# Attention block on eight cores: the second score quarter of the next token tile is queued ahead of the current tile's closing steps

## The chip, the cores and the metric

The kernel runs on all 8 cores of one Trainium2 chip as one program. Each core computes half of the tokens of one of four batch entries; there is no traffic between cores. The metric is the device time of the slowest core, in microseconds. Every row shown is of core 1, which was the slowest in the profiled execution.

## What is computed

Layer normalization, an attention-like block, a second layer normalization and a gated feed-forward block, on x of 4 x 4096 x 1024:

```python
# inside: attention block on xn = layernorm(x)
s = einsum('bni,oi->bno', xn, W_spin) + b_spin
mean_field = mean(s, axis=1)
global_influence = mean_field @ W_global.T
energy_fields = einsum('bnd,od->bno', s, W_J)
scores = einsum('bnd,bmd->bnm', energy_fields, s) / 32
affinities = softmax(scores, axis=-1)
local_field = einsum('bnm,bmd->bnd', affinities, s)
attn = tanh(beta * (s + global_influence + local_field))
x = x + layernorm(attn)
# feed-forward on layernorm(x), hidden size 3072, integer weights / 127
h = silu(gate) * up
x = x + layernorm(h @ w_down.T)
```

## The kernel before, in words

Each engine has its own list of instructions, written in program order by hand; counters (semaphores `st` for TensorE, `sv` for VectorE, `ss` for ScalarE) tie them together. Each engine works its list in order, so the order of the lists is the schedule. The stages follow one another: the projection s of all 4096 tokens (lines 167 to 291), the energies of the core's own 2048 tokens (lines 327 to 407), the attention (lines 431 to 655), the residual and second normalization (lines 685 to 817), the two halves of the feed-forward (lines 878 to 1060). The change is in the attention stage alone.

The attention stage treats 16 tiles `qt` of 128 own tokens. The 4096 keys are cut into four quarters `qi` of 1024. For one quarter:

- `c_scq`: TensorE makes the 128x1024 scores into one of three PSUM slots of `ps_q`, 16 matmuls (L443). It waits until the exponential three quarters earlier has read the slot.
- `c_fvq`: VectorE takes the row maximum of the quarter (`qm4`, L462) and scales it to the bias of the exponential (`biasq`, L466).
- `c_fexp`: ScalarE writes exp(scores/32 - maximum) to `P_sb` and its row sum to `rsq` (L487).
- `c_fptr`: ScalarE issues the DMA that transposes the quarter of `P_sb` into `PT_sb` (L506).

After the fourth quarter of a tile, VectorE takes the maximum over the four quarters and the differences (`m_col` L531, `dcol` L535), ScalarE makes the four correction factors (`cfac`, L545), VectorE multiplies the four transposed quarters with them (`PT_sb` L560), and TensorE makes the product with s in 64 matmuls (`ps_pv2`, L592), 16 for each quarter. In what follows this product is called the PV product. The closing steps of a tile read the product: VectorE scales it and adds the global term (`tmp1`, L610), adds s (`tmp2`, L615), ScalarE takes tanh (`attn_wb`, L628) and issues the store of it (L649), and VectorE takes the statistics of the result (L637, L638, L642). Since `c_inv32` and such end in digits, the profile prints them without.

Quarter 0 of tile `qt`+1 is worked ahead: its score matmuls are queued ahead of the PV product of `qt`, its maximum ahead of the closing steps on VectorE, its exponential and transpose ahead of tanh on ScalarE. Quarters 1, 2 and 3 of a tile are queued on all engines behind the closing steps of the tile before. `P_sb` has one buffer, `PT_sb`, `qm4`, `biasq` and `cfac` have two, `ps_pv2` has one.

Of the kernel before, what the change touches and what calls it, by code (L numbers as in the profile page):

```python
# [35 lines left out]
def build_program():  # L36
# [17 lines left out]
    with ctx:  # L54
# [18 lines left out]
        def vinc(sem, instr, k=1):  # L73
            instr.then_inc(sem.h, k)
            sem.n += k
            return sem.n
# [16 lines left out]
        def s_add(fn):  # L93
            sdefer.append(fn)
# [336 lines left out]
        def c_scq(qt, qi):  # L431
            qg = 4 * qt + qi
            slot = qg % 3
            w_slot = rec.get(("expg", qg - 3), 0)

            def ftsq(t, qt=qt, qi=qi, slot=slot, w_slot=w_slot):
                if qt == 0 and qi == 0:
                    t.wait_ge(sv.h, sv_energy)
                if w_slot:
                    t.wait_ge(ss.h, w_slot)  # L440
                for half in range(2):
                    for j in range(KC):
                        i = t.matmul(  # L443
                            ps_q[:, slot, half * 512:(half + 1) * 512],
                            energyT[:, j, qt * P:(qt + 1) * P],
                            s_FM[:, j, qi * 1024 + half * 512:
                                 qi * 1024 + (half + 1) * 512],
                            start=(j == 0), stop=(j == KC - 1))
                vinc(st, i)
            block.tensor(ftsq)  # L450
            rec[("scq", qt, qi)] = st.n

        def c_fvq(qt, qi):
            qg = 4 * qt + qi
            slot = qg % 3
            cp = qt % 2

            def fvq(v, qt=qt, qi=qi, slot=slot, cp=cp):
                v.wait_ge(st.h, rec[("scq", qt, qi)])
                if qi == 0 and qt >= 1:  # L460
                    v.wait_ge(ss.h, rec[("expq", qt - 1, 3)])
                i = v.reduce_max(out=qm4[:, cp, qi:qi + 1],  # L462
                                 in_=ps_q[:, slot, :], axis=AX.X)
                vinc(sv, i)
                v.wait_ge(sv.h, sv.n)
                i = v.tensor_scalar_mul(out=biasq[:, cp, qi:qi + 1],  # L466
                                        in0=qm4[:, cp, qi:qi + 1],
                                        scalar1=-INV32)
                vinc(sv, i)
            block.vector(fvq)  # L470
            rec[("qmaxb", qt, qi)] = sv.n

        def c_fexp(qt, qi):
            qg = 4 * qt + qi
            slot = qg % 3
            cp = qt % 2

            def fexp(s, qt=qt, qi=qi, slot=slot, cp=cp,
                     wv=rec[("qmaxb", qt, qi)],
                     wtr=rec.get(("ptr", qt - 1, qi), 0),  # L480
                     wrs=rec.get(("rsfix", qt - 1), 0)):
                s.wait_ge(sv.h, wv)
                if wtr:
                    s.wait_ge(wtr[0].h, wtr[1])
                if qi == 0 and wrs:
                    s.wait_ge(sv.h, wrs)
                s.activation(out=P_sb[:, qi * 1024:(qi + 1) * 1024],  # L487
                             in_=ps_q[:, slot, :], func=AF.Exp,
                             bias=biasq[:, cp, qi:qi + 1], scale=c_inv32[:],
                             accum_out=rsq[:, cp, qi:qi + 1]).then_inc(ss.h, 1)  # L490
            s_add(fexp)
            ss.n += 1
            rec[("expq", qt, qi)] = ss.n
            rec[("expg", 4 * qt + qi)] = ss.n

        def c_fptr(qt, qi):
            par = qt % 2
            sem = ptx[qi]
            w_pv = rec.get(("pvb", qt - 2, qi), 0)

            def fptr(s, qt=qt, qi=qi, par=par, sem=sem, w_pv=w_pv,
                     wss=rec[("expq", qt, qi)]):
                s.wait_ge(ss.h, wss)
                if w_pv:
                    s.wait_ge(st.h, w_pv)
                s.dma_start_transpose(  # L506
                    out=PT_sb[:, par, qi * 1024:(qi + 1) * 1024]
                    .rearrange("p (j q) -> p j q", j=8),
                    in_=P_sb[:, qi * 1024:(qi + 1) * 1024]
                    ).then_inc(sem.h, 16)  # L510
            s_add(fptr)
            sem.n += 16
            rec[("ptr", qt, qi)] = (sem, sem.n)

        def c_quarter(qt, qi):
            c_scq(qt, qi)
            c_fvq(qt, qi)
            c_fexp(qt, qi)
            c_fptr(qt, qi)

        c_quarter(0, 0)
        for qt in range(NT_OWN):
            par = qt % 2
            cp = qt % 2
            for qi in (1, 2, 3):
                c_quarter(qt, qi)

            def fvc(v, qt=qt, cp=cp, wcf=rec.get(("cfac", qt - 2), 0)):
# [72 lines left out]
            if qt + 1 < NT_OWN:  # L601
                c_fexp(qt + 1, 0)
                c_fptr(qt + 1, 0)

            def fv4(v, qt=qt, par=par):
                v.wait_ge(st.h, rec[("pv", qt)])
                v.wait_ge(sv.h, rec[("rsfix", qt)])
                if qt == 0:
                    v.wait_ge(sv.h, sv_gbc)
                i = v.scalar_tensor_tensor(  # L610
                    out=tmp1[:], in0=ps_pv2[:], scalar=rinv[:, qt:qt + 1],
                    in1=g_bc[:], op0=ALU.mult, op1=ALU.add)
                vinc(sv, i)
                v.wait_ge(sv.h, sv.n)
                i = v.tensor_tensor(out=tmp2[:], in0=tmp1[:],  # L615
                                    in1=s_tok[:, qt, :], op=ALU.add)
                vinc(sv, i)
# [463 lines left out]
def _get_nc():  # L1081
    global _NC_CACHE
    if _NC_CACHE is None:
        _NC_CACHE = build_program()
    return _NC_CACHE
# [44 lines left out]
```

## Time and profile before

| what | us |
|---|---|
| median of 3 runs | 1458.52 |
| lowest and highest run | 1452.59, 1558.11 |
| the profiled execution | 1454.24 |
| its span, slowest core | 1452.7 |
| its span, fastest core | 1429.1 |
| attention stage on core 1, first score matmul to last PV matmul | 321.9 to 825.7 |

The span runs from the first to the last instruction of a core. Busy times are of one engine; a PE that is busy is not always at its full clock, and the granted clock stands beside it, 1.00 for 2.4 GHz and 0.50 for 1.2 GHz.

### The profile page before, as it was taken

Reading aid. Unit: us, or ns where it says so; the run is one execution under the profiler, and the core shown is the slowest. Engines: PE = TensorE matmul, PEld = TensorE weight load, DVE = VectorE, ACT = ScalarE, POOL = GpSimd, SP = SyncE. Lnnn points to the kernel's source line nnn. Section 1 sums busy time; section 2 is a strip of 40 time slices with the busy share of each in tenths; the row PEclk is TensorE's granted clock in tenths of the full one; section 3 lists DMA queues with packets and bytes.
Section 4 is the critical chain, followed back from the end, with each engine's and each line's share of the span. In section 5 each row is a group of like instructions: output and inputs, shape, how many; then the busy total and the mean of one; then the engine's idle time right before and its main releaser. Section 6 shows DMA issues by size and latency. Waiting matters only on the chain.

```text
span 1452.7 us, 14357 instructions; the slowest of 8 cores (1429.1 to 1452.7 us)
## 1 busy us (share of the span) xinstructions
PE 1171.7 (81%) x5202; PEld 507.3 (35%) x5202; DVE 528.3 (36%) x867; ACT 222.5 (15%) x359; POOL 48.9 (3%) x60
## 2 busy tenths in 40 slices
PE   1778783979988999989999500099999999999997
PEld 0222231424434444434444200044444444444443
DVE  2343330963434334433334266512112122134343
ACT  0222120002222112222112100011111111100000
POOL 0000000000000000000000000101111111000000
PEclk9999897989999999999999855599999999999999
DMA  7886767001122211221211188753553636323332
GB/s 160 165 183 158 153 138 136 9 0 37 45 50 44 44 37 44 47 48 38 43 37 44 46 312 245 149 72 30 65 65 31 88 35 81 30 69 106 99 105 87
DMA packets 226421, 122.61 MB, mean 84 GB/s; under 512 B 203824, under 2 KB 203824, under 8 KB 226352
## 3 DMA queue, kind: packets, MB, share of 16 engines
q10 hardware_dynamic: 156672, 50.35, 17.0%
q0 software_dynamic: 56208, 25.17, 14.2%
q1 hardware_dynamic: 13472, 46.17, 10.3%
q8 instruction: 42, 0.69, 0.2%
q14 instruction: 27, 0.22, 0.1%
HBM read 88.12 MB, written 20.97 MB: 75 GB/s over the span
## 4 chain that ended last, share of the span: by engine, by line
PE 64%; DVE 10%; DMA 10%; ACT 7%; ACTq 5%; issue 3%; DVEq 0%; SPq 0%; POOL 0%; POOLq 0%
PE ps_pv L592 16%; PE ps_g L897 12%; PE ps_d L1001 11%; PE ps_u L908 11%; PE ps_s L247 6%; DMA xnT_sb<-xn_bf 5%; PE ps_e L343 4%; ACT P_sb L487 4%; ACTq L506 4%; PE ps_q L443 2%; DVE tmp L610 1%; DVE qm L462 1%; DMA xs<-x 1%; DVE tmp L615 1%; ACT attn_wb L628 1%
## 5 line engine op out<-in xcount | busy, mean ns | idle before, releaser
L592 PE MATMUL ps_pv<-s_tok,PT_sb 128*128 128x512 bf16 x1024 | 232.2, 389 | 48.8 <-DVE PT_sb L560 48.8
L897 PE MATMUL ps_g<-xn2T,wg_sb 128*128 128x512 bf16 x768 | 171.8, 382 | 117.4 <-DMA wu_sb<-wuT 117.4
L443 PE MATMUL ps_q<-s_FM,energyT 128*128 128x512 bf16 x1024 | 225.3, 381 | 0.9 <-DVE g_bc L402 0.9
L908 PE MATMUL ps_u<-xn2T,wu_sb 128*128 128x512 bf16 x768 | 169.7, 379 | 0.0
L931 DVE SCALAR_TENSOR_TENSOR h_act<-silu_b,ps_u 128x512 bf16<-128x512 f32 x96 | 66.0, 687 | 280.9 <-PE ps_u L908 280.9
L1001 PE MATMUL ps_d<-wdT_sb,h_act 128*128 128x512 bf16 x768 | 165.9, 379 | 1.0 <-DVE h_act L931 1.0
L592 PEld LDWEIGHTS ps_pv<-s_tok,PT_sb 128*128 128x128 bf16 x1024 | 101.1, 100 | 179.9 <-issue 67.5
L897 PEld LDWEIGHTS ps_g<-xn2T,wg_sb 128*128 128x128 bf16 x768 | 75.6, 98 | 209.9 <-issue 120.8
L443 PEld LDWEIGHTS ps_q<-s_FM,energyT 128*128 128x128 bf16 x1024 | 100.6, 98 | 123.0 <-issue 3.5
L247 PE MATMUL ps_s<-wspT_sb,xnT_sb 128*128 128x512 bf16 x512 | 133.4, 407 | 0.0
L1001 PEld LDWEIGHTS ps_d<-wdT_sb,h_act 128*128 128x128 bf16 x768 | 75.1, 98 | 91.9 <-issue 1.5
L908 PEld LDWEIGHTS ps_u<-xn2T,wu_sb 128*128 128x128 bf16 x768 | 75.2, 98 | 90.6
L487 ACT ACTIVATE P_sb<-ps_q,biasq,c_inv 128x1024 bf16<-128x1024 f32 x64 | 77.1, 1204 | 165.8 <-DVE biasq L466 117.7
L922 ACT ACTIVATE silu_b<-ps_g 128x512 f32<-128x512 f32 x96 | 57.3, 597 | 269.6 <-DVE h_act L931 154.8
L462 DVE TENSOR_REDUCE qm<-ps_q 128x1 f32<-128x1024 f32 x64 | 78.0, 1218 | 39.9 <-PE ps_q L443 39.5
L610 DVE SCALAR_TENSOR_TENSOR tmp<-ps_pv,rinv,g_bc 128x1024 f32<-128x1024 f32 x16 | 20.5, 1284 | 181.4 <-PE ps_pv L592 181.4
L243 PE MATMUL ps_s<-b_row,ones_row 1*128 1x512 bf16 x64 | 26.2, 410 | 73.5 <-DMA xnT_sb<-xn_bf 71.2
L343 PE MATMUL ps_e<-s_FM,wjT_sb 128*128 128x512 bf16 x256 | 58.1, 386 | 22.6 <-DMA wjT_sb<-wjT 21.9
L247 PEld LDWEIGHTS ps_s<-wspT_sb,xnT_sb 128*128 128x128 bf16 x512 | 47.2, 102 | 69.1 <-issue 29.1
L858 POOL DMA_DIRECT2D wg_sb<-wgT x24 | 21.1, 879 | 973.5 <-DMA xn2T<-xn_bf 702.8
L258 ACT CAST s_tok<-ps_s 128x1024 bf16<-128x1024 f32 x32 | 32.4, 1012 | 124.8 <-PE ps_s L247 122.0
L560 DVE TENSOR_SCALAR PT_sb<-PT_sb,cfac 128x1024 bf16<-128x1024 bf16 x64 | 28.2, 483 | 60.4 <-ACT cfac L545 56.6
(69 smaller groups left out, 481.8 us busy)
## 6 DMA issues: line engine op xcount, KB each, us to landing
xs<-x SPq DMA_DIRECT2D x16, 1024.0 KB, 6.3
xs<-x SPq DMA_DIRECT2D x4, 2048.0 KB, 14.1
x_sc<-x_buf ACTq DMA_DIRECT2D x16, 512.0 KB, 3.6
xs<-x_sc SPq DMA_DIRECT2D x16, 512.0 KB, 4.6
out<-out_b SPq DMA_DIRECT2D x16, 512.0 KB, 5.4
wg_sb<-wgT POOLq DMA_DIRECT2D x24, 256.0 KB, 5.2
wu_sb<-wuT POOLq DMA_DIRECT2D x24, 256.0 KB, 6.0
wdT_sb<-wdT POOLq DMA_DIRECT2D x4, 1536.0 KB, 13.8
```

Source lines behind the costliest of these rows:

```text
L247: i = t.matmul(ps_s[:, par, nb * 512:(nb + 1) * 512], xnT_sb[:, par, j * P:(j + 1) * P], wspT_sb[:, j, nb * 512:(nb + 1) * 512], start=Fal ...
L343: i = t.matmul(ps_e[:, slot, :], wjT_sb[:, j, m * P:(m + 1) * P], s_FM[:, j, tb * 512:(tb + 1) * 512], start=(j == 0), stop=(j == KC - 1))
L443: i = t.matmul(ps_q[:, slot, half * 512:(half + 1) * 512], energyT[:, j, qt * P:(qt + 1) * P], s_FM[:, j, qi * 1024 + half * 512: qi * 102 ...
L462: i = v.reduce_max(out=qm4[:, cp, qi:qi + 1], in_=ps_q[:, slot, :], axis=AX.X)
L487: s.activation(out=P_sb[:, qi * 1024:(qi + 1) * 1024], in_=ps_q[:, slot, :], func=AF.Exp, bias=biasq[:, cp, qi:qi + 1], scale=c_inv32[:], ...
L506: s.dma_start_transpose(out=PT_sb[:, par, qi * 1024:(qi + 1) * 1024] .rearrange("p (j q) -> p j q", j=8), in_=P_sb[:, qi * 1024:(qi + 1) * ...
L592: i = t.matmul(ps_pv2[:, nb * 512:(nb + 1) * 512], PT_sb[:, par, cb * P:(cb + 1) * P], s_tok[:, cb, nb * 512:(nb + 1) * 512], start=(cb == ...
L897: i = t.matmul(ps_g[:, tb, :], wg_sb[:, par, j, :], xn2T[:, j, tb * 512:(tb + 1) * 512], start=(j == 0), stop=(j == KC - 1))
L908: i = t.matmul(ps_u[:, tb, :], wu_sb[:, par, j, :], xn2T[:, j, tb * 512:(tb + 1) * 512], start=(j == 0), stop=(j == KC - 1))
L922: s.activation(out=silu_b[:, tb % 2, :], in_=ps_g[:, tb, :], func=AF.Silu).then_inc(ss.h, 1)
L931: i = v.scalar_tensor_tensor(out=h_act[:, hb, tb * 512:(tb + 1) * 512], in0=silu_b[:, tb % 2, :], scalar=INV127, in1=ps_u[:, tb, :], op0=A ...
L1001: i = t.matmul(ps_d[:, par, nb * 512:(nb + 1) * 512], h_act[:, cb, t_i * P:(t_i + 1) * P], wdT_sb[:, cb, nb * 512:(nb + 1) * 512], start=( ...
```

## The change

Quarter 1 is treated like quarter 0 on VectorE and ScalarE: it is emitted once before the loop for tile 0, and at the end of the part that works ahead for tile `qt`+1. The loop over a tile's own quarters begins with quarter 2.

```diff
         c_quarter(0, 0)
+        c_quarter(0, 1)
         for qt in range(NT_OWN):
             par = qt % 2
             cp = qt % 2
-            for qi in (1, 2, 3):
+            for qi in (2, 3):
                 c_quarter(qt, qi)
...
             if qt + 1 < NT_OWN:
                 c_fexp(qt + 1, 0)
                 c_fptr(qt + 1, 0)
+                c_scq(qt + 1, 1)
+                c_fvq(qt + 1, 1)
+                c_fexp(qt + 1, 1)
+                c_fptr(qt + 1, 1)
```

VectorE's list after the maximum of the next tile's quarter 0, up to the next tile's quarter 2. Before:

```order
L618 UNCONDITIONAL_BRANCH
L610 SCALAR_TENSOR_TENSOR tmp1<-ps_pv2,rinv,g_bc 128x1024
L615 TENSOR_TENSOR tmp2<-tmp1,s_tok 128x1024
L644 UNCONDITIONAL_BRANCH
L637 BN_STATS st6c<-attn_wb 128x6
L638 BN_STATS st6c<-attn_wb 128x6
L642 BN_AGGR mv2_all<-st6c 128x2
L470 UNCONDITIONAL_BRANCH
L462 TENSOR_REDUCE qm4<-ps_q 128x1
L466 TENSOR_SCALAR biasq<-qm4 128x1
L470 UNCONDITIONAL_BRANCH
L462 TENSOR_REDUCE qm4<-ps_q 128x1
```

The same place after the change (lines behind L521 have moved by one, behind L604 by five):

```order
L470 UNCONDITIONAL_BRANCH
L462 TENSOR_REDUCE qm4<-ps_q 128x1
L466 TENSOR_SCALAR biasq<-qm4 128x1
L623 UNCONDITIONAL_BRANCH
L615 SCALAR_TENSOR_TENSOR tmp1<-ps_pv2,rinv,g_bc 128x1024
L620 TENSOR_TENSOR tmp2<-tmp1,s_tok 128x1024
L649 UNCONDITIONAL_BRANCH
L642 BN_STATS st6c<-attn_wb 128x6
L643 BN_STATS st6c<-attn_wb 128x6
L647 BN_AGGR mv2_all<-st6c 128x2
L470 UNCONDITIONAL_BRANCH
L462 TENSOR_REDUCE qm4<-ps_q 128x1
```

The maximum of quarter 1 and its bias have moved from behind the five closing steps to ahead of them; the maximum of quarter 2 is now the first behind them.

ScalarE's list from the correction factors of one tile to those of the next. Before:

```order
L545 ACTIVATE cfac<-dcol 128x4
L487 ACTIVATE P_sb,rsq<-ps_q,biasq,c_inv32 128x1024
L506 DMA_TRANSPOSE PT_sb<-P_sb 128x8x128
L628 ACTIVATE attn_wb<-tmp2,beta_sb 128x1024
L649 DMA attn_sc<-attn_wb 128x1024
L487 ACTIVATE P_sb,rsq<-ps_q,biasq,c_inv32 128x1024
L506 DMA_TRANSPOSE PT_sb<-P_sb 128x8x128
L487 ACTIVATE P_sb,rsq<-ps_q,biasq,c_inv32 128x1024
L506 DMA_TRANSPOSE PT_sb<-P_sb 128x8x128
L487 ACTIVATE P_sb,rsq<-ps_q,biasq,c_inv32 128x1024
L506 DMA_TRANSPOSE PT_sb<-P_sb 128x8x128
L545 ACTIVATE cfac<-dcol 128x4
```

After:

```order
L546 ACTIVATE cfac<-dcol 128x4
L487 ACTIVATE P_sb,rsq<-ps_q,biasq,c_inv32 128x1024
L506 DMA_TRANSPOSE PT_sb<-P_sb 128x8x128
L487 ACTIVATE P_sb,rsq<-ps_q,biasq,c_inv32 128x1024
L506 DMA_TRANSPOSE PT_sb<-P_sb 128x8x128
L633 ACTIVATE attn_wb<-tmp2,beta_sb 128x1024
L654 DMA attn_sc<-attn_wb 128x1024
L487 ACTIVATE P_sb,rsq<-ps_q,biasq,c_inv32 128x1024
L506 DMA_TRANSPOSE PT_sb<-P_sb 128x8x128
L487 ACTIVATE P_sb,rsq<-ps_q,biasq,c_inv32 128x1024
L506 DMA_TRANSPOSE PT_sb<-P_sb 128x8x128
L546 ACTIVATE cfac<-dcol 128x4
```

One exponential and one transpose, those of quarter 1, have moved from behind tanh to ahead of it. TensorE's list is the same in both kernels: the PV product of a tile, then quarters 1, 2 and 3 of the next tile, then quarter 0 of the one after. The change reaches 15 of the 16 tiles, all but the first, which has no closing steps ahead of it.

## Rows read from the trace of the kernel before

**Rows 1.** The page's part 4: the chain that ended last.

```profile
PE 64%; DVE 10%; DMA 10%; ACT 7%; ACTq 5%; issue 3%; DVEq 0%; SPq 0%; POOL 0%; POOLq 0%
```

**Rows 2.** The waits of TensorE: for whom, us in total, times, longest.

```profile
PE ps_pv L592 <- DVE PT_sb L560: 48.8, 16, 6.3
```

**Rows 3.** Timeline of one tile: start, us, engine, line, operation, in brackets idle before.

```profile
450.75 13.98 PE L443 MATMUL ps_q<-s_FM,energyT 128*128 128x512 bf16 x64
451.09 1.28 DVE L610 SCALAR_TENSOR_TENSOR tmp<-ps_pv,rinv,g_bc 128x1024 f32<-128x1024 f32 x1 [10.69 <-PE ps_pv L592]
452.48 1.23 DVE L615 TENSOR_TENSOR tmp<-tmp,s_tok 128x1024 f32<-128x1024 f32 x1
453.86 1.15 ACT L628 ACTIVATE attn_wb<-tmp,beta_sb 128x1024 bf16<-128x1024 f32 x1 [11.96 <-DVE tmp L615]
455.08 0.34 ACTq L649 DMA_DIRECT2D attn_sc<-attn_wb  x1
455.11 0.69 DVE L637 BATCH_NORM_STATS2 st6c<-attn_wb 128x6 f32<-128x512 bf16 x1 [1.40 <-ACT attn_wb L628]
...
456.62 1.20 DVE L462 TENSOR_REDUCE qm<-ps_q 128x1 f32<-128x1024 f32 x1
457.93 0.15 DVE L466 TENSOR_SCALAR biasq<-qm 128x1 f32<-128x1 f32 x1
458.03 1.22 DVE L462 TENSOR_REDUCE qm<-ps_q 128x1 f32<-128x1024 f32 x1
458.23 1.20 ACT L487 ACTIVATE P_sb<-ps_q,biasq,c_inv 128x1024 bf16<-128x1024 f32 x1 [3.23 <-DVE biasq L466]
...
459.65 1.23 ACTq L506 DMA_TRANSPOSE PT_sb<-P_sb  x1
461.05 1.21 ACT L487 ACTIVATE P_sb<-ps_q,biasq,c_inv 128x1024 bf16<-128x1024 f32 x1 [1.52 <-issue]
461.38 1.22 DVE L462 TENSOR_REDUCE qm<-ps_q 128x1 f32<-128x1024 f32 x1 [1.87 <-PE ps_q L443]
...
462.71 0.15 DVE L466 TENSOR_SCALAR biasq<-qm 128x1 f32<-128x1 f32 x1
...
463.87 1.20 ACT L487 ACTIVATE P_sb<-ps_q,biasq,c_inv 128x1024 bf16<-128x1024 f32 x1 [1.53 <-DVE dcol L535]
...
465.30 1.23 ACTq L506 DMA_TRANSPOSE PT_sb<-P_sb  x1
466.63 0.21 ACT L545 ACTIVATE cfac<-dcol 128x4 f32<-128x4 f32 x1 [1.47 <-issue]
466.94 1.28 DVE L560 TENSOR_SCALAR PT_sb<-PT_sb,cfac 128x1024 bf16<-128x1024 bf16 x3 [3.57 <-ACT cfac L545]
...
467.57 13.97 PE L592 MATMUL ps_pv<-s_tok,PT_sb 128*128 128x512 bf16 x64 [2.85 <-DVE PT_sb L560]
```

**Rows 4.** Timeline of TensorE: the four late PV products that took over 14 us.

```profile
651.34 15.26 PE L592 MATMUL ps_pv<-s_tok,PT_sb 128*128 128x512 bf16 x64 [2.83 <-DVE PT_sb L560]
...
683.55 15.66 PE L592 MATMUL ps_pv<-s_tok,PT_sb 128*128 128x512 bf16 x64 [3.14 <-DVE PT_sb L560]
...
715.87 15.42 PE L592 MATMUL ps_pv<-s_tok,PT_sb 128*128 128x512 bf16 x64 [2.85 <-DVE PT_sb L560]
...
809.21 16.52 PE L592 MATMUL ps_pv<-s_tok,PT_sb 128*128 128x512 bf16 x64 [6.31 <-DVE PT_sb L560]
```

**Rows 5.** Stretches: us, busy PE, PEld, DVE, ACT, POOL, granted clock, DMA, GB/s.

```profile
467.57:469.57 2.00, 2.00 (x10) 0.93 (x11) 1.53 (x6) 0.00 (x0) 0.00 (x0) 1.00 0.12 27
...
809.21:811.21 2.00, 2.00 (x5) 0.69 (x6) 1.52 (x6) 0.00 (x0) 0.00 (x0) 0.50 0.09 17
...
107.93:109.93 2.00, 2.00 (x5) 0.64 (x6) 1.90 (x4) 0.00 (x0) 0.00 (x0) 0.50 0.60 132
```

**Rows 6.** Timeline of TensorE in the projection stage: a gap of 5 us.

```profile
107.93 0.58 PE L243 MATMUL ps_s<-b_row,ones_row 1*128 1x512 bf16 x1 [5.01 <-DMA xnT_sb<-xn_bf]
```

## The prediction

> **What bounds the kernel now.** I read the page's chain first. It runs through TensorE for 64% of the span, and through VectorE, ScalarE and ScalarE's issues for 10, 7 and 5% [rows 1]. The change touches only the attention stage, so I then asked where TensorE waits there. It waits for one thing: the PV product waits for the transposed quarters that VectorE has multiplied with the correction factors, 48.8 us in 16 waits [rows 2]. Fourteen of these are of 2.8 to 3.2 us, as [rows 3, 4] show, the first is shorter, and the last is 6.31 us because no quarter 0 of a next tile stands in front of it.
>
> What sets that wait is seen in the timeline of one tile [rows 3]. Count from the tile's first score matmul at 450.75; I call this the tile's start. TensorE needs 13.98 us for its 64 score matmuls and would then be ready, but the PV product starts at 467.57, 16.82 us after the tile's start. Follow the other two engines. VectorE begins the closing steps of the tile before at 451.09 and, with tanh on ScalarE in between, gets to the maximum of quarter 1 only at 456.62, although its scores were there long before: 16 of 64 matmuls are 3.5 us, so they ended near 454.2. From then on ScalarE is a chain without slack: exponential 458.23, transpose issue 459.65, exponential 461.05, issue 462.47, exponential 463.87, issue 465.30, factors 466.63, then VectorE's multiplication 466.94 and the PV product 467.57. The third exponential could have begun at about 463.01, which is 0.30 after its bias at 462.71 (the lag that the first one shows, 457.93 to 458.23), but it comes at 463.87, since ScalarE is late by 0.86 us. So the wait has two reasons: VectorE's closing steps delay quarter 1, and ScalarE has three exponentials and three issues to get through behind that.
>
> **The change, part by part.** Nothing is added or removed: the same instructions run, in the same order on TensorE. Two steps on VectorE (maximum and bias of quarter 1) and two on ScalarE (its exponential and its transpose issue) move ahead of the closing steps. Moving the exponential off the end of ScalarE's chain is worth up to 0.86 us per tile. But VectorE works its list in order, and quarter 1's scores exist only 3.5 us after the PV product ends. What is queued behind that new wait is tmp1, tmp2, tanh (through tmp2), the statistics, and then quarter 2. So the closing steps, which VectorE did in the time when it had nothing else to do, now stand between quarter 1 and quarter 2.
>
> I lay out the new tile with lags from [rows 3] only, all in us from the tile's start:
> - Maximum of quarter 1: quarter 3's was taken 10.63 after the tile's start, when 48 matmuls were done; 32 matmuls earlier is 6.91 less (two quarters of 3.45 us), so 3.72. Bias: 1.31 later (456.62 to 457.93), 5.03.
> - tmp1 follows 0.10 behind the bias (457.93 to 458.03), 5.13. tmp2 is 1.39 later, 6.52, and tanh could go 1.38 later, 7.90.
> - ScalarE: exponential of quarter 1 at 5.33 (0.30 after the bias), its issue 1.42 later at 6.75, and ScalarE is free for the next 1.40 later, 8.15. Tanh starts at the later of 7.90 and 8.15: 8.15.
> - The statistics start 1.25 after tanh does, 9.40, and the next maximum 1.51 after them (455.11 to 456.62): quarter 2's maximum at 10.91. Its scores were ready at about 7.2.
> - Bias of quarter 2 at 12.22, maximum of quarter 3 at 12.32. Exponential of quarter 2 at 12.52, issue 13.94, exponential of quarter 3 at 15.34 (its bias, 12.32 + 1.33 = 13.65, is no longer what it waits for), issue 16.77, factors 1.33 later at 18.10, VectorE's multiplication 0.31 later at 18.41, PV product 0.63 later: 19.04.
>
> Before it was 16.82. Each tile's PV product starts 2.22 us later, and nothing else takes that up, since the next tile starts when the product ends. One way to see the sum: quarter 2's maximum was at 458.03, or 7.28, and is now at 10.91, 3.63 later; one exponential and issue less on ScalarE (2.82 from 458.23 to 461.05) sets in against that only in part, since the second exponential was already 1.4 us late before (its bias at 458.03 + 1.33 = 459.36 would have allowed 459.66). Over 15 tiles that is 15 x 2.22 = 33.3 us. The store of attn_wb moves too; its issue is 0.34 us and stands right behind tanh as before, long before the exponential of quarter 2 at 12.52, so I cost it at nothing. The transposes keep their distance to the multiplication or gain some. The late tmp1 frees the one buffer of the product at about 6.4, and it is not written again before 19.04, so this costs nothing either.
>
> The second term is TensorE's clock. The gap in front of a PV product grows from 2.85 to 2.85 + 2.22 = 5.07 us. After a gap of 2.85 the clock mostly stays at 1.00, that is 2.4 GHz [rows 5]; only three of the fourteen middle products began or ran partly at 0.50, 1.2 GHz, and took 15.26, 15.66 and 15.42 in place of 13.97 [rows 4], which is 1.29, 1.69 and 1.45 more, 4.4 in sum. After the gap of 6.31 the clock was 0.50 and the product took 16.52, 2.55 more [rows 4, 5]. After the gap of 5.01 in the projection stage the clock was 0.50 as well, and the first matmul took 0.58 [rows 5, 6]. A gap of 5.07 is beside these two, so I expect a fall in every tile. The price of one lies between nothing (if the clock stays) and 2.55; I take 1.48, the mean of the three middle ones, because they are falls in the same steady stream, and keep 2.55 as the upper end. Fourteen tiles pay (the last one pays already): 14 x 1.48 = 20.7, less the 4.4 that the kernel before pays: 16.3 us.
>
> The Trainium skill has a rule for this, in TensorE: Matmul & The Clock Gate, section HAM oscillation: a loop whose every round leaves the array idle for long enough starts every round at the lower clock and pays for it each time. The rows at 809 and 107.93 agree; no row shows it for a round of this loop. By that rule all 14 fall, without it the clock term would be between -4.4 and nothing.
>
> Sum: 33.3 + 16.3 = 49.6 us on the profiled execution's 1454.24: 1503.8, rounded to 1504. The median of the runs shown is 1458.52, 4.3 above this execution, so the same change on it would be 1508; that is inside the range.
>
> **The rivals.**
> - The clock stays up. For it: eleven of fourteen gaps of about 2.85 did no harm. Against: the two nearest rows on the far side, 5.01 and 6.31. Time: 1454.24 + 33.3 = 1487.5, or 1483.1 if the three present falls vanish too.
> - Each fall costs as much as the last tile's. For it: the gap of 5.07 is nearer to 6.31 than to 2.85. Time: 14 x 2.55 = 35.7, less 4.4, plus 33.3, is 64.6: 1518.8.
> - Not slower: ScalarE's relief decides. If the closing steps got past quarter 1 on VectorE, or were hidden beside its scores, quarter 3's bias would be what the chain waits for, the third exponential would start 0.86 earlier, and 15 tiles would gain 12.9: 1441.3. The point from which it decides is the start of quarter 2's maximum. From it to the PV product I count 19.04 - 10.91 = 8.13 us, so the change breaks even if that maximum starts 16.82 - 8.13 = 8.69 after the tile's start, and loses beyond. My layout has 10.91, and the closing steps and the waits between them fill VectorE's list for 5.9 us behind the bias at 5.03. Against this rival stands that no row of [rows 3] shows VectorE out of its order. The skill's page on the clock gate also says, in its table of the engine (queue depth), that ScalarE and VectorE take their queues strictly in order; by it this rival falls away.
> - The change does nothing: TensorE's list is the same, so it could be that the quarters' steps only trade places. For it there would have to be slack between quarter 1 and the end of the tile, and [rows 3] shows none beyond 0.86. Time: 1454.
>
> **How the numbers follow.** My forecast (delay and a fall per tile) has 0.67, the clock that stays 0.10, the heavy falls 0.14, the relief 0.07, no effect 0.02. The range for 8 in 10 leaves out the last two and part of the ends: 1486 to 1519. A measurement tells about 2% from no change, 29 us. The forecast and the heavy falls are slower by more, and about half of the rival in which the clock stays, which comes out at 1483 to 1488, right at 2%: 0.67 + 0.14 + 0.05 = 0.86. Within 2%: the other half, the no-effect case and most of the relief, 0.05 + 0.02 + 0.06 = 0.13. Faster by over 2%: 0.01, since even the relief gives 0.9%.
>
> **What would show it.** In the changed kernel's timeline of a middle tile: quarter 1's maximum 3.7 us after the tile's start and not 5.9; tmp1 right behind it at about 5.1; tanh behind the transpose issue at 8.15; quarter 2's maximum at 10.9; the PV product at 19.0. TensorE's wait for the multiplied quarters should rise from 48.8 us by 33, to about 82. The middle PV products should take about 15.4 us with a granted clock of 0.50 at their start, and the stage's mean clock should fall. I am wrong in the first term if quarter 2's maximum comes before 8.7, and in the second if the middle products stay at 13.97 or go to 16.5. A longer time in any other stage would have no place in this account.

## The result and the profile after

The changed kernel takes 1508.0 us (median) where the kernel before took 1454.9 in runs beside it: ratio 1.038, 95% interval 1.036 to 1.041. The medians are over all runs, while the ratios here and below leave out the executions that fell into a slower state, so they are not the quotient of the medians. The changed kernel is slower by 53 us by the medians and 56 by the ratio, inside the range and 4 us above the predicted time. The profiled execution's slowest core is now core 2, with a span of 1514.9 us.

The page's chain that ended last, of the changed kernel:

```profile
PE 65%; DMA 10%; DVE 9%; ACT 7%; ACTq 6%; issue 3%; DVEq 0%; SPq 0%; POOL 0%; POOLq 0%
```

It reads almost like [rows 1]: shares over the whole span hide a loss of 4% that sits in one stage. The waits of TensorE show it, the line that answers to [rows 2]:

```profile
PE ps_pv L593 <- DVE PT_sb L561: 82.8, 16, 8.6
```

48.8 us have become 82.8, that is 34.0 more; on core 1, the core of [rows 2], they have become 82.3, 33.5 more. The rest is in how long the PV products take. TensorE's group of them on the page of the changed kernel (busy us, mean ns of one, idle before):

```profile
L593 PE MATMUL ps_pv<-s_tok,PT_sb 128*128 128x512 bf16 x1024 | 253.0, 413 | 82.8 <-DVE PT_sb L561 82.8
```

Before, the same 1024 matmuls were busy for 232.2 us at 389 ns (this is core 2 against core 1). One tile in the middle, the timeline that answers to [rows 3]:

```profile
502.26 13.98 PE L443 MATMUL ps_q<-s_FM,energyT 128*128 128x512 bf16 x64
505.99 1.22 DVE L462 TENSOR_REDUCE qm<-ps_q 128x1 f32<-128x1024 f32 x1 [17.04 <-PE ps_q L443]
507.31 0.15 DVE L466 TENSOR_SCALAR biasq<-qm 128x1 f32<-128x1 f32 x1
507.49 1.28 DVE L615 SCALAR_TENSOR_TENSOR tmp<-ps_pv,rinv,g_bc 128x1024 f32<-128x1024 f32 x1
...
509.04 1.25 ACTq L506 DMA_TRANSPOSE PT_sb<-P_sb  x1
510.45 1.15 ACT L633 ACTIVATE attn_wb<-tmp,beta_sb 128x1024 bf16<-128x1024 f32 x1 [1.53 <-DVE tmp L620]
...
513.21 1.20 DVE L462 TENSOR_REDUCE qm<-ps_q 128x1 f32<-128x1024 f32 x1
...
514.82 1.20 ACT L487 ACTIVATE P_sb<-ps_q,biasq,c_inv 128x1024 bf16<-128x1024 f32 x1 [3.23 <-DVE biasq L466]
...
517.67 1.20 ACT L487 ACTIVATE P_sb<-ps_q,biasq,c_inv 128x1024 bf16<-128x1024 f32 x1 [1.56 <-issue]
...
520.45 0.20 ACT L546 ACTIVATE cfac<-dcol 128x4 f32<-128x4 f32 x1 [1.48 <-issue]
520.76 1.28 DVE L561 TENSOR_SCALAR PT_sb<-PT_sb,cfac 128x1024 bf16<-128x1024 bf16 x3 [4.15 <-ACT cfac L546]
521.39 16.05 PE L593 MATMUL ps_pv<-s_tok,PT_sb 128*128 128x512 bf16 x64 [5.15 <-DVE PT_sb L561]
```

Two things are to be seen. The bracket of the first maximum says that VectorE sat idle for 17.04 us until TensorE had made quarter 1's scores. In [rows 3] the bracket of tmp1 says 10.69: VectorE used the moment at which the PV product ended, and now it lets 3.5 us of the most crowded part of the tile pass. And tmp1 has no bracket at all: the product that it reads had ended when the tile started, and it stood behind quarter 1's maximum and bias for the 5.2 us since.

Three of TensorE's PV products, and the first 6 us of the second of them in stretches of 2 us (the granted clock is the third number from the end), answer to [rows 4, 5]:

```profile
451.29 15.27 PE L593 MATMUL ps_pv<-s_tok,PT_sb 128*128 128x512 bf16 x64 [5.13 <-DVE PT_sb L561]
...
485.51 16.92 PE L593 MATMUL ps_pv<-s_tok,PT_sb 128*128 128x512 bf16 x64 [5.13 <-DVE PT_sb L561]
...
869.55 16.05 PE L593 MATMUL ps_pv<-s_tok,PT_sb 128*128 128x512 bf16 x64 [8.60 <-DVE PT_sb L561]
```

```profile
485.51:487.51 2.00, 2.00 (x5) 0.71 (x6) 1.57 (x7) 0.00 (x0) 0.00 (x0) 0.50 0.10 19
487.51:489.51 2.00, 2.00 (x6) 0.76 (x5) 1.33 (x2) 0.36 (x1) 0.00 (x0) 0.50 0.00 0
489.51:491.51 2.00, 2.00 (x6) 0.68 (x5) 0.00 (x0) 0.94 (x2) 0.00 (x0) 0.50 0.00 0
```

The middle products are the 14 between the first tile's and the last tile's. On this core all 14 now start at 1.2 GHz (clock 0.50). I call a product that starts or partly runs at 1.2 GHz a fall. The product at 485.51 spends at least 6 us there: 17 matmuls in three stretches of 2 us, where the stretch at 467.57 of before held 10 in one.

To keep the attention stage apart from the other stages, whose length differs by a few us from core to core and from execution to execution, I use one measure below: from the start of the stage's first score matmul to the start of its very last PV matmul, the 64th of the sixteenth product, mean of the eight cores of the profiled execution. It is 501.9 us before and 556.9 after: 55.0 more, against about 55 in the ratio. The time ahead of the stage (312.5 and 316.1) and behind it (627.5 and 627.7) has no part in the loss: ahead of it the code is the same in all kernels, and the eight others below have 309.9 to 316.2.

### The profile page after: what moved, and what is told of

Its sections match the earlier page's. It is cut to its first block, busy times and chain, and to the rows that moved or that the text cites. A ratio compares the mean times of both kernels' runs of the same rounds, so it can differ in the third digit from the quotient of the medians.

```text
span 1514.9 us, 14357 instructions; the slowest of 8 cores (1487.3 to 1514.9 us)
## 1 busy us (share of the span) xinstructions
PE 1192.5 (79%) x5202; PEld 512.3 (34%) x5202; DVE 528.4 (35%) x867; ACT 222.5 (15%) x359; POOL 48.9 (3%) x60
## 4 chain that ended last, share of the span: by engine, by line
PE 65%; DMA 10%; DVE 9%; ACT 7%; ACTq 6%; issue 3%; DVEq 0%; SPq 0%; POOL 0%; POOLq 0%
PE ps_pv L593 17%; PE ps_g L902 11%; PE ps_d L1006 11%; PE ps_u L913 11%; DMA xnT_sb<-xn_bf 5%; PE ps_s L247 5%; PE ps_q L443 5%; ACT P_sb L487 4%; PE ps_e L343 4%; ACTq L506 4%; DVE qm L462 3%; DMA xn2T<-xn_bf 2%; DMA xs<-x 1%; ACT attn_wb L633 1%; DMA wjT_sb<-wjT 1%
## 5 line engine op out<-in xcount | busy, mean ns | idle before, releaser
L593 PE MATMUL ps_pv<-s_tok,PT_sb 128*128 128x512 bf16 x1024 | 253.0, 413 | 82.8 <-DVE PT_sb L561 82.8
L593 PEld LDWEIGHTS ps_pv<-s_tok,PT_sb 128*128 128x128 bf16 x1024 | 106.2, 105 | 229.7 <-issue 129.3
L343 PEld LDWEIGHTS ps_e<-s_FM,wjT_sb 128*128 128x128 bf16 x256 | 25.1, 100 | 58.2 <-issue 31.3
```

The source lines that it names most:

```text
L343: i = t.matmul(ps_e[:, slot, :], wjT_sb[:, j, m * P:(m + 1) * P], s_FM[:, j, tb * 512:(tb + 1) * 512], start=(j == 0), stop=(j == KC - 1))
L593: i = t.matmul(ps_pv2[:, nb * 512:(nb + 1) * 512], PT_sb[:, par, cb * P:(cb + 1) * P], s_tok[:, cb, nb * 512:(nb + 1) * 512], start=(cb == ...
```

## The experiments

Eight more kernels. The stage column is the measure just named. The falls are those of the 14 middle PV products of a core, and the last column is what they add over 13.97 us each; both are ranges over the six cores whose matmuls all stand in the records. "Filled" is explained with e3.

| kernel | ratio | 95% interval | stage us | gap of a middle tile us | middle falls per core | us that they add |
|---|---|---|---|---|---|---|
| before | 1 | | 501.9 | 2.85 | 0 to 3 | 0 to 4.5 |
| changed | 1.038 | 1.036 to 1.041 | 556.9 | 5.1 | 14 | 24.3 to 25.8 |
| e1 | 1.040 | 1.036 to 1.043 | 555.1 | 4.3 + 0.6 | 14 | 21.6 to 24.5 |
| e2 | 1.000 | 0.998 to 1.001 | 496.9 | 2.0 | 6 to 8 | 10.1 to 13.4 |
| e3 | 1.021 | 1.019 to 1.024 | 532.3 | 5.1, filled but for 1.1 | 0 | 0 |
| e4 | 1.051 | 1.048 to 1.055 | 574.2 | 5.7 | 14 | 30.8 to 32.1 |
| e5 | 0.988 | 0.985 to 0.991 | 484.1 | 2.0, filled but for 0.7 | 0 | 0 |
| e6 | 0.969 | 0.966 to 0.973 | 458.5 | 0.4 | 0 | 0 |
| e7 | 0.981 | 0.977 to 0.985 | 472.5 | 1.3 | 0 | 0 |
| e8 | 0.998 | 0.995 to 1.002 | 497.6 | 2.85, filled but for 1.1 | 0 | 0 |

**Which engine's order costs: e1.** Only VectorE's half of the change; ScalarE keeps the order of before. Against the changed kernel:

```diff
                 c_scq(qt + 1, 1)
                 c_fvq(qt + 1, 1)
-                c_fexp(qt + 1, 1)
-                c_fptr(qt + 1, 1)
...
             rec[("attn_dma", qt)] = (dsm[qt % 2], dsm[qt % 2].n)
+            if qt + 1 < NT_OWN:
+                c_fexp(qt + 1, 1)
+                c_fptr(qt + 1, 1)
```

> Only the VectorE half of the change: the maximum of quarter 1 ahead of the closing steps, its exponential and transpose issue behind tanh as before. Theory (VectorE's order makes the loss): closing steps still start at 5.1 us after the tile's start, quarter 2's maximum at 10.7, PV product at 18.9, so 15 x 2.06 = 31 us later plus falls of the clock for 21: ratio to before about 1.036, nearly that of the full change (1.038). Rival (ScalarE's order, tanh behind one more exponential and issue, makes the loss): ratio about 1.00.

Measured: 1.040, with the changed kernel's 1.038 inside its interval. VectorE's order alone makes the whole loss; that ScalarE has tanh behind one more exponential adds nothing that can be measured, as the layout had it (tanh at 7.90 or at 8.15). One tile of e1:

```profile
501.22 3.61 PE L443 MATMUL ps_q<-s_FM,energyT 128*128 128x512 bf16 x16 [0.64 <-ACT P_sb L487]
...
509.13 15.26 PE L593 MATMUL ps_pv<-s_tok,PT_sb 128*128 128x512 bf16 x64 [4.30 <-DVE PT_sb L561]
```

The tile starts at 490.06, so the product comes 19.07 after it (expected 18.9). The bracket of the first line is a wait that I had not expected: with its exponential late, quarter 1 holds its PSUM slot until the next tile's quarter 0 needs it. It splits the gap in two, 0.64 and 4.30, and does not delay the product, which waits for VectorE anyway.

**Which closing steps cost: e2.** Quarter 1's maximum goes between tmp2 and the statistics, its exponential behind tanh and the store. Against the changed kernel:

```diff
+            if qt + 1 < NT_OWN:
+                c_scq(qt + 1, 1)
+                c_fvq(qt + 1, 1)
             def fv5(v, qt=qt, par=par):
...
             rec[("attn_dma", qt)] = (dsm[qt % 2], dsm[qt % 2].n)
+            if qt + 1 < NT_OWN:
+                c_fexp(qt + 1, 1)
+                c_fptr(qt + 1, 1)
```

The four lines that the change put ahead of the closing steps are taken out. On VectorE, e2 differs from e1 in one thing only: tmp1 and tmp2 stand ahead of quarter 1's maximum and not behind it.

> Quarter 1's maximum stands between tmp2 and the statistics, its exponential right behind tanh and the store. Theory (what counts is that tmp1 and tmp2 run while VectorE would wait for quarter 1's scores): quarter 1's maximum at 3.7, quarter 2's at 7.2, PV product at 16.0, which is 0.87 earlier than before; 15 tiles give 13 us, and with a gap of 2.0 us the three clock falls of before go: 1437 us, ratio 0.988. Rival (any step that puts a closing step behind quarter 1 costs): ratio above 1.00.

Measured: 1.000, neither of the two. The timeline of TensorE tells which part held:

```profile
492.16 13.97 PE L593 MATMUL ps_pv<-s_tok,PT_sb 128*128 128x512 bf16 x64 [2.00 <-DVE PT_sb L561]
505.97 13.98 PE L443 MATMUL ps_q<-s_FM,energyT 128*128 128x512 bf16 x64
521.95 15.66 PE L593 MATMUL ps_pv<-s_tok,PT_sb 128*128 128x512 bf16 x64 [2.01 <-DVE PT_sb L561]
```

The product starts 15.98 us after the tile's start, where 16.0 was expected: the schedule gained its 0.85 us per tile. What bounds it now is seen in VectorE's line for quarter 3 of that tile:

```profile
516.60 1.23 DVE L462 TENSOR_REDUCE qm<-ps_q 128x1 f32<-128x1024 f32 x1 [1.97 <-PE ps_q L443]
```

VectorE reaches quarter 3 early and waits 1.97 us for its scores, at 10.63 after the tile's start as in [rows 3]; the third exponential comes 0.86 us earlier than before, and what is left of the gap, 2.0 us, is the chain behind those scores. But every second product or so takes 15.66 instead of 13.97, although the gap in front of it is shorter than before's. I had expected the falls to vanish with a shorter gap, and they became more: 6 to 8 of 14 per core. The stage shows the balance, 501.9 to 496.9; the total time shows no difference.

**The two terms apart: e3, e5, e8.** TensorE is given matmuls in the time in which it would wait. They go into the PSUM slot that quarter 1 of the next tile overwrites, so the result does not change. 18 in the changed kernel (e3), 6 in e2 (e5), 8 in the kernel before (e8). Only the idle time is filled, and 0.7 to 1.1 us of it stay. The edit of e3, against the changed kernel:

```diff
+                if bq == 0 and qt + 1 < NT_OWN:
+                    def fill(t, qt=qt, w=rec[("expq", qt, 2)]):
+                        t.wait_ge(ss.h, w)
+                        for r in range(18):
+                            t.matmul(ps_q[:, (4 * qt + 5) % 3, 0:512],
+                                     energyT[:, 0, 0:P], s_FM[:, 0, 0:512],
+                                     start=True, stop=True)
+                    block.tensor(fill)
                 def ftv(t, qt=qt, bq=bq, par=par):
```

> The changed kernel with 18 matmuls more ahead of each PV product but the last, in the time in which TensorE would wait (their result is overwritten by the next scores). Theory (two terms, delay and clock): PV products at 13.97 us each with the clock at 1.00, their start still 19.1 us after the tile's start; only the delay of about 34 us less the 4.4 that before loses by its own falls remains: ratio about 1.020. Rival (the long PV products come from something else, such as the operands arriving late): they stay at 15.3 to 16.9 and the ratio stays at 1.038 or rises by the added matmuls.

> The kernel of e2 with 6 matmuls more in each gap of 2.0 us. Theory (e2's 13 us of schedule were given back by falls of the clock in seven of its fourteen middle PV products): all PV products but the first and last at 13.97, gap with work in it, ratio about 0.988. Rival (e2's gain was lost elsewhere, outside the attention stage): PV products at 13.97 and the ratio still about 1.00.

> The kernel before with 8 matmuls more in each gap of 2.85 us. Theory (the clock term of before is small, about 4 us on a core): ratio 0.994 to 1.000, the middle PV products all at 13.97 and their start still 16.8 us after the tile's start. Rival (before loses as much to the clock as the changed kernel does): ratio 0.985.

e3 measured 1.021. Its tile from the timeline of TensorE, and the clock at its product's start:

```profile
485.90 13.98 PE L443 MATMUL ps_q<-s_FM,energyT 128*128 128x512 bf16 x64
499.89 4.04 PE L592 MATMUL ps_q<-s_FM,energyT 128*128 128x512 bf16 x18
504.99 13.97 PE L602 MATMUL ps_pv<-s_tok,PT_sb 128*128 128x512 bf16 x64 [1.06 <-DVE PT_sb L561]
```

```profile
504.99:506.99 2.00, 2.00 (x10) 0.94 (x11) 1.52 (x6) 0.00 (x0) 0.00 (x0) 1.00 0.11 25
```

The product starts 19.09 us after the tile's start, as late as in the changed kernel (19.13), and takes 13.97 at a clock of 1.00. So the long products are the clock's doing, and the loss can be taken apart. The table has the differences from the kernel before, means of the eight cores, rounded one by one; "later" is the sum over tiles of how much later after its tile's start the product starts.

| us against before | products later, tiles 2 to 16 | first tile's product later | middle falls | falls of the first and last product | stage |
|---|---|---|---|---|---|
| changed | 33.4 | 0.3 | 22.8 | -1.5 | 55.0 |
| e3 | 33.4 | 1.7 | -2.1 | -2.6 | 30.4 |
| e2 | -13.2 | 0.1 | 9.4 | -1.3 | -5.0 |
| e5 | -13.2 | 0.1 | -2.2 | -2.6 | -17.8 |
| e8 | 0.1 | 0.2 | -2.1 | -2.5 | -4.3 |

The delay is the same with and without the falls: 33.4 us, 2.23 for each of 15 tiles. With the gaps filled the stage is 24.6 us shorter than in the changed kernel, and 25.0 of that are the middle falls. The first tile's gap is only 2.2 us, so that there 18 matmuls of 4.04 us delay the product. Before has 2.2 us of middle falls (mean of the cores) and 1.7 of the first product, which the fills take away; the last product has no fill in any kernel, and what its fall adds changes from kernel to kernel without a pattern that shows.

e5 measured 0.988, just what e2 had been expected to reach: its products start 15.98 us after the tile's start and none of the middle ones falls. (In e5's text I wrote seven falls of fourteen; on the profiled core of e2 it was six.) e8 measured 0.998, with 1 inside its interval: its products start 16.84 after the tile's start, the falls of before are gone, and the stage is 4.3 us shorter. For the kernel before, the clock's part in these gaps is worth hardly anything.

**A second point for the layout: e4.** Quarter 2 is moved ahead of the closing steps like quarter 1. Against the changed kernel:

```diff
         c_quarter(0, 1)
+        c_quarter(0, 2)
...
-            for qi in (2, 3):
+            for qi in (3,):
...
                 c_fptr(qt + 1, 1)
+                c_scq(qt + 1, 2)
+                c_fvq(qt + 1, 2)
+                c_fexp(qt + 1, 2)
+                c_fptr(qt + 1, 2)
```

> Quarters 1 and 2 both ahead of the closing steps. Theory (the layout of lags): closing steps start at 8.6, quarter 3's maximum at 14.4, PV product at 19.7, so 2.84 later than before in 15 tiles, 43 us, plus falls of about 21: ratio about 1.044. Rival (each quarter put ahead costs what the first did, 2.3 us per tile): PV product at 21.4, ratio about 1.06.

Measured: 1.051, between the two ratios, but the schedule is the theory's:

```profile
495.00 13.98 PE L443 MATMUL ps_q<-s_FM,energyT 128*128 128x512 bf16 x64
514.71 16.78 PE L594 MATMUL ps_pv<-s_tok,PT_sb 128*128 128x512 bf16 x64 [5.73 <-DVE PT_sb L562]
...
551.03 15.70 PE L594 MATMUL ps_pv<-s_tok,PT_sb 128*128 128x512 bf16 x64 [5.73 <-DVE PT_sb L562]
```

The product comes 19.71 after the tile's start (19.7 expected, 21.4 by the rival). What I missed is the clock again: the products alternate between about 15.7 and 16.8, and the middle ones cost 31 to 32 us on a core, 29 more than before's own, where I had put in about 21. The delay is 43.2 us in the 15 tiles, where I had 43.

**A version that beats both: e7 and e6.** e7 is the kernel before with the correction factors made ahead of quarter 3's transpose issue, e6 is e2 with the same edit. The edit of e7, against before:

```diff
-            for qi in (1, 2, 3):
-                c_quarter(qt, qi)
+            c_quarter(qt, 1)
+            c_quarter(qt, 2)
+            c_scq(qt, 3)
+            c_fvq(qt, 3)
+            c_fexp(qt, 3)
...
             rec[("cfac", qt)] = ss.n
+            c_fptr(qt, 3)
```

> The kernel before, with the factors ahead of quarter 3's transpose issue and nothing else. Theory: PV product at 15.4 instead of 16.8, 16 x 1.4 = 22 us; falls of the clock after gaps of 1.45 us can go either way: ratio 0.980 to 0.990. Rival (the end of the tile is not bound by ScalarE's list): ratio 1.00.

> The kernel of e2, and the correction factors made on ScalarE ahead of quarter 3's transpose issue. Theory: the factors come 1.4 us earlier, the PV product 14.6 us after the tile's start, gap 0.6 us, no fall of the clock: 15 x 2.2 = 33 us and the 4.4 of the falls of before, ratio about 0.972. Rival (quarter 3's transpose, now issued 0.3 us later, or the multiplication becomes what the product waits for): product not before 15.5, ratio above 0.985.

e7 measured 0.981, inside its 0.980 to 0.990. One tile of it:

```profile
504.14 13.98 PE L443 MATMUL ps_q<-s_FM,energyT 128*128 128x512 bf16 x64
519.40 13.97 PE L596 MATMUL ps_pv<-s_tok,PT_sb 128*128 128x512 bf16 x64 [1.29 <-DVE PT_sb L564]
```

The product starts 15.26 us after the tile's start (15.4 expected), and none of the middle ones falls. e6 measured 0.969 (0.972 expected), 1413.5 us in the median. One tile of e6:

```profile
496.73 13.98 PE L443 MATMUL ps_q<-s_FM,energyT 128*128 128x512 bf16 x64
...
510.20 0.19 ACT L548 ACTIVATE cfac<-dcol 128x4 f32<-128x4 f32 x1
510.43 1.25 ACTq L506 DMA_TRANSPOSE PT_sb<-P_sb  x1
...
511.13 13.97 PE L596 MATMUL ps_pv<-s_tok,PT_sb 128*128 128x512 bf16 x64 [0.42 <-DVE PT_sb L564]
...
513.56 0.49 DVE L564 TENSOR_SCALAR PT_sb<-PT_sb,cfac 128x1024 bf16<-128x1024 bf16 x1 [1.78 <-DMA PT_sb<-P_sb]
```

The factors are made before the issue, the product starts 14.40 after the tile's start (14.6 expected), and TensorE waits 0.42 us. The last quarter's transpose is now late for VectorE (1.78 of waiting), but TensorE needs it only after three quarters of the product, some 10 us behind its start, so this wait costs nothing.

## Why the prediction was right

**What bounds the stage.** Right. The wait of the PV product for the multiplied quarters rose by 33.4 us in the 15 tiles that the change reaches (mean of the cores), where the text had 33.3.

**The layout of lags.** Right, to 0.1 us at every step. Forecast and measured, from the tile's start: quarter 1's maximum 3.72 and 3.73, tmp1 5.13 and 5.23, tanh 8.15 and 8.19, quarter 2's maximum 10.91 and 10.95, exponential of quarter 3 15.34 and 15.41, PV product 19.04 and 19.13. The differences come to 0.09 us on this core. Part of that is the core: core 2's gaps were longer than core 1's by 0.04 us before, and the delay against before is 2.23 per tile, forecast 2.22. The 3.45 us that the text takes for a quarter's scores stands in no row shown there. The timelines bear it out: 64 matmuls take 13.98 us and 18 take 4.04, so 16 more take 3.46. e1 shows that VectorE's order alone makes the loss, and e2, which differs from e1 on VectorE only in having tmp1 and tmp2 ahead of quarter 1's maximum, that it is their position. e2 and e4 came out at 15.98 and 19.71, as laid out.

**The break-even point.** The text put it at 8.69 us for quarter 2's maximum, from the lags behind it. It was not tried as such; in e2, with that maximum at 7.17, the product came earlier than before and in the change, at 10.95, later, which is one on either side of it. The fixed distance of 8.13 us from that maximum to the product holds only where ScalarE's list behind it is what bounds; in e2 it is 8.81, because there quarter 3's scores bound it.

**The clock.** The mechanism was right and is shown by e3: all 14 middle products fell, and none did with the gap filled. The rule of the Trainium skill, TensorE: Matmul & The Clock Gate, section HAM oscillation, that a loop with long idle stretches starts each round at the lower clock, agrees here: 14 of 14 rounds, 25.0 us of stage time. The size was put too low, in the term "I take 1.48, the mean of the three middle ones": on the profiled core the fourteen take 25.8 us more, 1.84 each, where the text had 20.7. Three readings were too few for a price that ran from 1.3 to 3.0 here; three of core 2's fourteen took 16.9 us, beyond the 16.5 that the text had named as a sign of being wrong, and the others 15.3 to 16.1. The credit taken off for before's own falls, 4.4, was that of one core; the mean over the cores is 2.2. So the clock term is 25.0 - 2.2 = 22.8 in place of 16.3, 6.5 more. The falls of the first and last product, which the text left as they were, took 1.5 less than before, and the delay came to 0.4 more with the first tile. Together that is the 5.4 us by which 49.6 fell short of the stage's 55.0. The other end, 2.55 for each, was too high as a mean. That the 1.5 us stand against the 6.5 and made the miss smaller is chance.

**The rivals.** That the clock stays up is out (14 of 14 fell). That the change does nothing is out with the ratio. That ScalarE's relief decides is out for the change, and the relief itself is real: in e2 and e5, with tmp1 and tmp2 ahead of quarter 1, the third exponential and the product come some 0.86 us earlier per tile.

## What to carry to other kernels

Before putting work ahead of a step on an in-order engine, ask what that work waits for: VectorE had the closing steps ready when the PV product ended, and the quarter put ahead of them had its scores only 3.5 us later. Place work that is ready in front of work that is not yet, and lay out the few instructions of one round with lags from the trace; here that gave the starts to 0.1 us. Count idle time in front of a matmul burst twice, once as the wait and once for the clock. And look for a small result that the other engines wait for and that stands behind a long issue: here the factors, 0.2 us, behind 1.25.

## What was not expected of the hardware

A shorter gap does not mean fewer falls of the clock. With gaps of 2.85 us (before) 0 to 3 of 14 middle products fell on a core, with gaps of 2.0 (e2) 6 to 8, with 1.3 (e7) and less none, with 4.3 (e1) and more all. Even the same gap goes both ways: in e6 the last product, behind a gap of 3.87 us, fell on five cores and not on the three others. Cores 1 and 3:

```profile
761.38 16.42 PE L596 MATMUL ps_pv<-s_tok,PT_sb 128*128 128x512 bf16 x64 [3.87 <-DVE PT_sb L564]
```

```profile
757.85 13.97 PE L596 MATMUL ps_pv<-s_tok,PT_sb 128*128 128x512 bf16 x64 [3.87 <-DVE PT_sb L564]
```

There is order in the falls. In e2 they come at almost every second tile, in the kernel before they stand side by side, two or three on each of the four cores that have any, and in the changed kernel the length runs in a cycle, on the profiled core 16.92, 16.05, 15.62, 15.41, 15.29 and again 16.93. What decides between a fall and none was not settled: the runs show that it is not the length of the gap alone, and the next guess, the gap's place in time, was not tested by itself. For an estimate this means that the price of a fall is read from a whole run of products, 1.7 to 2.3 us each as means here, not from three.
